# Moving each point's extra TensorE work from behind the maxima to between the scores and the maxima

## The chip, the cores and the metric

The kernel runs on one core of one Trainium2 chip. The metric is the device time of one execution in microseconds (us), shown as the median of three runs.

## What is computed

A batch of 32 sequences of 512 tokens and 256 channels goes through a parallel block: causal attention of 16 heads of 16 channels with ALiBi slopes, and a mixture of 8 experts with top-2 routing and a capacity of 80 tokens for each expert and sequence.

```python
xn = layernorm(x)
q, k, v = split(xn @ w_attn.T)                    # 16 heads of 16
att = softmax(q @ k.T / 4 + slopes * rel, masked where rel > 0)
attn = (att @ v) @ w_proj.T
probs = softmax(xn @ Wr); top 2 of 8 experts, each keeps its first 80 tokens of a sequence
h = relu(buf @ W1 + b1); y = h @ W2 + b2          # for each expert
out = x + attn + sum over the two experts of (y * prob)
```

## The kernel before

There are three phases, one after the other: attention (with the layernorm, the projections and the router's logits), routing, and the experts. Only the attention phase is touched.

The attention phase takes the 32 sequences in 32 **turns** (`run_turns`: turn 0, a loop over turns 1 to 29, turn 30 without the normalisation of a later sequence, turn 31 also without the next sequence's front work). A turn has 24 **points** k: 8 pairs of heads times 3 units r = k mod 3 (`UNITS`). The queue of each engine is written out by hand, point by point, and the engines meet only through semaphores.

At point k of turn i TensorE (PE) does three things:

- **S_k**, `scores(pr, r)`, L909 to L925: the transposed scores of pair k // 3, with keys on partitions. ScalarE (ACT) turns them into exponentials (`exps`, L750) and counts `exp_done`. In the points of pair 0 the masks are added by small matmuls (L922).
- **M_k**, `score_maxima(*head, r)`, L883 to L902: the scores of the pair that is four ahead (`LEAD`), the other way round, with the mask added by small matmuls (L898). VectorE (DVE) reduces them to row maxima (`maximum`, L585) and counts `m_done`.
- **P_k**, `piece(...)`, L953 to L976: one piece of other work. Every point of a middle turn has one. In turn they are, from k = 0: `turn_y` (L950), `qk` (L799), `weighted_sums` part 0 (L940), `qk`, sums part 1, `qk`, `turn_y`, `qk`, sums 0, `values` (L799), sums 1, `values`, `turn_y`, `transpose_y` (L814), sums 0, `transpose_y`, sums 1, `project` (L799), `turn_y`, `project`, sums 0, `transpose_x` (L814), sums 1, `transpose_x`.

At four points (k = 2, 8, 14, 20) `turn_c` (L906) transposes the negated maxima ahead of S_k. At k = 4 `router` (L836) makes the next sequence's logits in a spare corner of the PSUM slot that M_4 uses.

**Where results go.** S and M share three PSUM slots of two banks in a ring, in the order S_0, M_0, S_1, M_1, and so on. So S_k has to wait until DVE has read M_(k-2) (`m_done`, L989), and M_k until ACT has read S_(k-1) (`exp_done`, L997). The pieces with `ps_m` as output (`qk`, `values`, `project` and the transposes) share one bank: each waits until the one before it has been taken out by ACT or DVE. Sums and `turn_y` share the bank `ps_y`, and the sums of a new group of heads wait for `normalise` (DVE, L606 and L608).

**VectorE's order** at point k (`turn`, L671 to L680) is fixed: first `evacuate`, which takes out the result of the piece at point k - 1 (`low_qk` L573 at k = 2, 4, 6, 8; `normalise` at 1, 7, 13, 19; `keep_yt` at 16; `add_input` L625 at 18 and 20; `keep_xt` L561 at 0), then `maximum` of M_k, then at k = 5, 11, 17, 23 `negate` (L595, L598), then `between`: `statistics` (L527) at 5, 6, 9, 10, `guess` (L534 to L545) at 10, `scale_x` (L554) at 14 to 17, `w_amax` (L665) at 21 and 22.

```python
evacuate(i, k, first, front)
if head:
    maximum(*head, r)
    if r == UNITS - 1 and head[1] % 2 == 1:
        negate(head[0], head[1] // 2)
between(i, k, norm)
```

GpSimd (POOL) masks the exponentials of each group's second pair (`mask`, L484), splits `x` and `y` into two halves, and does the square root. SyncE's queue (SP) issues the transfers.

Of the kernel before, what the change touches and what calls it, by code (L numbers as in the profile page):

```python
# [85 lines left out]
def attention_phase(nc, top, x, waT, wpT, wr, w1, w2, c_krows, c_ident, c_ident32, c_maskT, xhl_dram, acc_dram,  # L86
# [7 lines left out]
    with ExitStack() as ctx:  # L94
# [6 lines left out]
        def sem(name):  # L101
            return top.enter_context(nc.semaphore(name))
# [172 lines left out]
        exp_done = sem("exp_done")  # L275
# [27 lines left out]
        ROUTER_AT = 4  # L303
# [9 lines left out]
        def pair_ahead(i, pr, front):  # L313

            if pr + LEAD < PAIRS:
                return i, pr + LEAD
            return (i + 1, pr + LEAD - PAIRS) if front else None
# [13 lines left out]
        with nc.Block() as block:  # L331
# [462 lines left out]
            def _(pe):  # L794
# [22 lines left out]
                def transpose_x(b, part, has_y):  # L817

                    if part:
                        pe.wait_ge(xt_hi, b + 1)  # L820
                    elif has_y:
                        pe.wait_ge(p_kept, 2 * (b - 3) + 2)
                    elif not first_batch(b):
                        pe.wait_ge(v_kept, 2 * b)
                    pe.wait_ge(xhl_split, 2 * b + part + 1)
                    transpose_rows(xhl[:, :, part]).then_inc(t_ready, 1)

                def router(b):

                    pe.wait_ge(xt_hi, b + 1)  # L830
                    pe.wait_ge(xt_lo, b + 1)
                    for j in range(NT):
                        at = 2 * P + j * 2 * E
                        for n in range(2 * NC):
                            part, c = n // NC, n % NC
                            last = pe.matmul(units[:, M_SLOT[ROUTER_AT % UNITS], 0, at:at + 2 * E],  # L836
                                             xT[:, part, c, j * P:(j + 1) * P],
                                             wrs[:, c].rearrange("p l e -> p (l e)"), start=(n == 0),
                                             stop=(n == 2 * NC - 1), skip_group_check=True)
                    last.then_inc(r_ready, 1)  # L840

                def qk(b, n):

                    h, is_k = n // 2, n % 2
                    if n == 0:
                        pe.wait_ge(xt_hi, b + 1)
                        pe.wait_ge(xt_lo, b + 1)
                    else:
                        pe.wait_ge(qk_lo, 4 * b + n)
                    at = is_k * C + h * P  # L850
                    products(ps_m[:], lambda l, c: wa[:, l, c, at:at + P], lambda r, c: xT[:, r, c, :]).then_inc(qk_ready, 1)

                def values(b, n):

                    if n:
                        pe.wait_ge(v_kept, 2 * b + 1)
                    else:
                        pe.wait_ge(qk_lo, 4 * b + 4)
                    row_products(lambda l, c, j: xT[:, l, c, (2 * n + j) * P:(2 * n + j + 1) * P],
                                 lambda r, c: wa[:, r, c, 2 * C:3 * C]).then_inc(v_ready, 1)  # L860

                def transpose_y(b, part, front):

                    if part:
                        pe.wait_ge(yt_hi, b + 1)
                    elif front:
                        pe.wait_ge(v_kept, 2 * (b + 2) + 2)
                    else:
                        pe.wait_ge(p_kept, 2 * b)
                    pe.wait_ge(y_split, 2 * b + part + 1)  # L870
                    transpose_rows(y_hl[:, part]).then_inc(yt_ready, 1)

                def project(b, n):

                    if n:
                        pe.wait_ge(p_kept, 2 * b + 1)
                    else:
                        pe.wait_ge(yt_hi, b + 1)
                        pe.wait_ge(yt_lo, b + 1)
                    row_products(lambda l, c, j: yT[:, l, c, (2 * n + j) * P:(2 * n + j + 1) * P],  # L880
                                 lambda r, c: wp[:, r, c, :]).then_inc(p_ready, 1)
# [27 lines left out]
                def scores(pr, r):  # L909

                    for kt in SCORE_TILES[r]:
                        at, size = P_OFF[kt] - r * T, T - kt * P
                        for s in range(2):
                            rows = slice(64 * s, 64 * s + K_SCORES)
                            last = pe.matmul(units[:, S_SLOT[r], s, at:at + size], k_st[rows, pr, kt * P:(kt + 1) * P],  # L915
                                             q_st[rows, pr, kt * P:T], start=True, stop=pr > 0, skip_group_check=True)
                        if pr == 0:

                            for half, n in ((0, P // 2), (1, P)):
                                for s in range(2):  # L920
                                    rows = slice(64 * s, 64 * s + 64)
                                    last = pe.matmul(units[:, S_SLOT[r], s, at:at + n], maskT[rows, 1, half],  # L922
                                                     maskT[rows, 0, half, 0:n], start=False, stop=(half == 1),
                                                     skip_group_check=True)
                    last.then_inc(st_ready, 1)  # L925
# [20 lines left out]
                def turn_y(b, g):  # L946

                    pe.wait_ge(y_kept, 4 * b + g + 1)
                    for j in range(NT):
                        last = pe.transpose(ps_y[:, j * P:(j + 1) * P], y_sums[:, j * P:(j + 1) * P], ident32[:])  # L950
                    last.then_inc(y_turned, 1)

                def piece(i, k, first, norm, front):  # L953

                    if front:
                        if k in Q_K_AT:
                            qk(i + 1, Q_K_AT.index(k))
                        if k in VALUES_AT:
                            values(i + 1, VALUES_AT.index(k))
                    if not first:  # L960
                        if k in Y_TURNED_AT:
                            transpose_y(i - 1, Y_TURNED_AT.index(k), front)
                        if k in PROJECT_AT:
                            project(i - 1, PROJECT_AT.index(k))
                    if norm and k in X_TURNED_AT:
                        transpose_x(i + 2, X_TURNED_AT.index(k), not first)
                    for g in range(NG):
                        late = g == NG - 1
                        b = i - 1 if late else i
                        if not (late and first) and k in (SUMS_AT[g], SUMS_AT[g] + 2):  # L970
                            weighted_sums(b, g, (k - SUMS_AT[g]) // 2)
                        over = SUMS_AT[g] + 4
                        if over < POINTS and k == over and not (late and first):
                            turn_y(b, g)
                        if over >= POINTS and k == over - POINTS and not first:
                            turn_y(i - 1, g)  # L976

                def turn(i, first=False, norm=True, front=True):
                    for k in range(POINTS):
                        pr, r = k // UNITS, k % UNITS  # L980
                        head, turned = pair_ahead(i, pr, front), turned_c(i, k, front)
                        before = POINTS * i + k
                        if k == ROUTER_AT and front:
                            pe.wait_ge(exp_done, before)
                            router(i + 1)
                        if r == 0 and pr % 2 == 0:
                            pe.wait_ge(c_in[pr // 2], 64 * (i + 1))
                        if head or k == POINTS - LEAD * UNITS or k == POINTS - LEAD * UNITS + 1:
                            pe.wait_ge(m_done, before + LEAD * UNITS - 1)  # L989
                        if not head:  # L990
                            pe.wait_ge(exp_done, before - 2)
                        if turned:
                            turn_c(*turned)
                        scores(pr, r)
                        if head:
                            if k or not first:
                                pe.wait_ge(exp_done, before)  # L997
                            score_maxima(*head, r)
                        piece(i, k, first, norm, front)

                transpose_x(0, 0, False)
                transpose_x(0, 1, False)
# [743 lines left out]
```

## Time and profile before

| | |
|---|---|
| three runs, median (lowest to highest) | 2704.0 us (2700.26 to 2706.85) |
| the profiled execution: its time; span in the trace | 2700.85 us; 2699.1 us |
| busy, share of the span: PE, DVE, ACT, POOL | 88%, 70%, 61%, 34% |
| turn 0 starts; turn 31 starts; routing phase starts | 83.83 us; 1458.9 us; about 1513 us |
| a middle turn, start to start | 44.43 us |

A row of the timeline gives the start in us from the span's start, the busy time, the engine, the line, the operation and how many instructions are merged in it; the bracket at its end is the idle time before it and what ended it. PE's weight loads have rows of their own (PEld). A matmul's end is modelled, and successive rows overlap by 0.05 to 0.2 us, so what a group costs its engine is better read from its start to the start of the next. The busy share of PE therefore looks higher than its work is.

### The profile page before, as it was taken

To read this page: it belongs to the slowest core of one execution; us is meant where nothing else is said; L and a number is where in the kernel's file an instruction comes from. 1 tells how busy PE (TensorE), PEld (TensorE's weight loads), DVE (VectorE), ACT (ScalarE), POOL (GpSimd) and SP (SyncE) were. 2 spreads that over 40 slices of the span, in tenths; PEclk is the share of its full clock that TensorE was granted. 3 is DMA by queue.
4 is the path that set the end of the run, shared out by engine and by line. 5 is a ranking of instruction groups with operands and counts; after the bars stand their busy time and mean duration, and the time that the engine had idled before them with its cause. 6 is when DMAs were issued, how large, how long until landed. Compare 5 with 4: busy or idle time off the path is not lost. (4 is left out here: it accounts for less than half of the span.)

```text
span 2699.1 us, 77883 instructions
## 1 busy us (share of the span) xinstructions
PE 2372.2 (88%) x27524; PEld 1529.3 (57%) x27524; DVE 1900.5 (70%) x3399; ACT 1651.5 (61%) x2455; POOL 923.6 (34%) x1447
## 2 busy tenths in 40 slices
PE   2799999999999999999999219999999999999991
PEld 1355555555555555555554107777777777777771
DVE  3889999998999999999897584455455554555542
ACT  1466767666666666666667336666656665665660
POOL 2244444444445454444443100031322222222224
PEclk9899999999999999999999659999999999999996
DMA  2334343434343434343432451143433343333434
GB/s 88 106 123 141 117 143 115 146 116 144 115 146 116 149 109 150 111 147 111 152 112 96 160 171 61 54 127 126 123 111 120 120 124 115 119 118 116 129 91 142
DMA packets 261507, 329.42 MB, mean 122 GB/s; under 512 B 36138, under 2 KB 217946, under 8 KB 261210
## 3 DMA queue, kind: packets, MB, share of 16 engines
q1 hardware_dynamic: 249060, 293.70, 33.5%
q0 software_dynamic: 12288, 33.57, 4.3%
q8 instruction: 104, 1.70, 0.3%
q14 instruction: 55, 0.45, 0.1%
HBM read 204.41 MB, written 121.63 MB: 121 GB/s over the span
## 5 line engine op out<-in xcount | busy, mean ns | idle before, releaser
L750 ACT ACTIVATE probs<-units,scales 128x1024 f32<-128x1024 f32 (+1 forms) x768 | 736.6, 968 | 242.3 <-PE units L915 205.8
L585 DVE TENSOR_REDUCE maxima<-units 128x2 f32<-128x768 f32 (+3 forms) x1024 | 812.1, 818 | 92.1 <-PE units L898 91.7
L1410 POOL DMA_INDIRECT yg<-y_scratch,rows_q x256 | 271.6, 1061 | 895.9 <-DMA y_scratch<-yo 481.1
L484 POOL TENSOR_SCALAR_AFFINE_SELECT probs<-probs 128x512 f32<-128x512 f32 x512 | 315.8, 635 | 605.8 <-ACT probs L750 600.8
L1450 ACT ACTIVATE relu<-ps_h,b1s,scales 128x320 f32<-128x320 f32 x512 | 316.2, 618 | 309.0 <-PE ps_h L1588 306.7
L1588 PE MATMUL ps_h<-xb,w1s 128*128 128x320 f16 x3072 | 503.0, 300 | 1.1 <-DVE xb L1475 0.7
L1601 PE MATMUL ps_o<-w2s,hs 128*128 128x256 f16 x3072 | 420.5, 273 | 7.7 <-DVE yo L1502 7.7
L1492 DVE TENSOR_TENSOR hs<-relu,hs 128x640 f16<-128x640 f32 x256 | 209.4, 824 | 304.1 <-ACT hs L1450 304.0
L1588 PEld LDWEIGHTS ps_h<-xb,w1s 128*128 128x128 f16 x3072 | 295.4, 98 | 103.3 <-ACT hs L1450 1.1
L1601 PEld LDWEIGHTS ps_o<-w2s,hs 128*128 128x128 f16 x3072 | 299.0, 98 | 75.3 <-DVE yo L1502 11.4
L940 PE MATMUL ps_y<-probs,v_ones 128*32 128x512 f32 (+3 forms) x4096 | 329.9, 439 | 6.1 <-DVE y_nrm L608 6.0
L892 PE MATMUL units<-k_st,q_st 51*128 51x384 f16 (+3 forms) x2048 | 285.8, 301 | 49.8 <-ACT probs L750 43.6
L1450 ACT ACTIVATE hs<-ps_h,b1s,scales 128x320 f16<-128x320 f32 x512 | 311.9, 609 | 0.0
L915 PE MATMUL units<-q_st,k_st 53*128 53x512 f16 (+3 forms) x2048 | 275.8, 304 | 4.9 <-DMA q_st<-c_rows 4.1
L898 PEld LDWEIGHTS units<-maskT 64*128 64x128 bf16 x4096 | 182.6, 95 | 78.6 <-issue 1.4
L1571 PE MATMUL ps_x<-place,xg 128*128 128x320 f16 x1024 | 163.3, 303 | 57.1 <-DMA xg<-xhl_scratch 49.6
L1514 DVE SCALAR_TENSOR_TENSOR spare<-yg,weight,spare 128x256 f32<-128x256 f32 x256 | 106.9, 480 | 149.8 <-DMA spare<-acc_scratch 113.9
L799 PE MATMUL ps_m<-xT,wa 128*128 128x512 f16 x768 | 192.6, 388 | 20.6 <-DVE xT L561 13.6
L898 PE MATMUL units<-maskT 64*128 64x64 bf16 x4096 | 202.2, 189 | 0.0
L915 PEld LDWEIGHTS units<-q_st,k_st 53*128 53x128 f16 x2048 | 80.9, 93 | 184.4 <-issue 123.5
L940 PEld LDWEIGHTS ps_y<-probs,v_ones 128*32 128x32 f32 x4096 | 112.2, 109 | 117.5 <-issue 83.8
L892 PEld LDWEIGHTS units<-k_st,q_st 51*128 51x128 f16 x2048 | 99.3, 94 | 116.8 <-ACT probs L750 104.7
(142 smaller groups left out, 2737.0 us busy)
## 6 DMA issues: line engine op xcount, KB each, us to landing
qk_scratch<-qk_rows SPq DMA_DIRECT2D x128, 256.0 KB, 2.3
xg<-xhl_scratch SPq DMA_DIRECT2D x64, 512.0 KB, 3.9
q_st<-qk_scratch SPq DMA_DIRECT2D x256, 96.0 KB, 2.2
k_st<-qk_scratch SPq DMA_DIRECT2D x256, 96.0 KB, 2.2
xin<-x SPq DMA_DIRECT2D x32, 512.0 KB, 4.2
xhl_scratch<-xhl SPq DMA_DIRECT2D x32, 512.0 KB, 2.6
qk_scratch<-qk_rows SPq DMA_DIRECT2D x128, 128.0 KB, 2.0
w_share<-w SPq DMA_DIRECT2D x64, 256.0 KB, 5.0
```

Source lines behind the costliest of these rows:

```text
L484: pool.affine_select(out=own, in_=own, pattern=[[0, HPG], [1, P]], compare_op=ALU.is_ge, fill=0.0, base=0, channel_multiplier=-1).then_inc ...
L585: last = dve.tensor_reduce(maxima[:, g % 2, :, at_q:at_q + 1].rearrange("p s o -> p (s o)"), units[:, M_SLOT[r], :, at:at + n], AX.X, ALU.max)
L750: act.activation(probs[:, g % 2, 2 * jj:2 * jj + 2, r * T:r * T + size], units[:, S_SLOT[r], :, 0:size], ACT.Exp, scale=sc(S_INV)).then_in ...
L892: pe.matmul(units[:, M_SLOT[r], s, at:at + n], q_st[rows, pr, qt * P:n], k_st[rows, pr, 0:n], start=True, stop=False, skip_group_check=True)
L898: last = pe.matmul(units[:, M_SLOT[r], s, key:key + P // 2], maskT[rows, 0, half], maskT[rows, 1, half, half * (P // 2):(half + 1) * (P // ...
L915: last = pe.matmul(units[:, S_SLOT[r], s, at:at + size], k_st[rows, pr, kt * P:(kt + 1) * P], q_st[rows, pr, kt * P:T], start=True, stop=p ...
L940: last = pe.matmul(ps_y[32 * j:32 * j + 32, kt * P:T], v_ones[:, kt, g * HPG + j, :], probs[:, g % 2, j, P_OFF[kt]:P_OFF[kt] + T - kt * P] ...
L1410: pool.indirect_dma_start(yg[:, k, j], None, y_dram[odd], bass.IndirectOffsetOnAxis(ap=rows_q[:, k, bb, j:j + 1], axis=0)).then_inc(yg_lan ...
L1450: last = act.activation(dst, ps_h[:, k % H_BANKS, 0:GS], ACT.Relu, bias=b1s[:, e, m:m + 1], scale=sc(UP_SC))
L1492: dve.tensor_tensor(hs[:, half, 1, at:at + 2], relu[:, at:at + 2], hs[:, half, 0, at:at + 2], ALU.subtract).then_inc(h_lo, 1)
L1588: last = pe.matmul(ps_h[:, k % H_BANKS, 0:GS], w1s[:, l, c, e, at:at + P], xb[:, r, c, e].rearrange("p b s -> p (b s)"), start=(n == 0), s ...
L1601: last = pe.matmul(ps_o[:, t, 0:C], hs[:, half, l, k, lo:hi], w2s[:, r, half * MH + k, e], start=(half == 0 and k == 0 and n == 0), stop=( ...
```

## The change

Within each point PE does S_k, P_k, M_k in place of S_k, M_k, P_k. The wait for `exp_done` goes with M_k. At k = 4 the router moves from ahead of S_4 to between P_4 and M_4. The other engines' queues are as they were.

```diff
                         before = POINTS * i + k
-                        if k == ROUTER_AT and front:
-                            pe.wait_ge(exp_done, before)
-                            router(i + 1)
                         if r == 0 and pr % 2 == 0:
                             pe.wait_ge(c_in[pr // 2], 64 * (i + 1))
...
                         scores(pr, r)
+
+                        piece(i, k, first, norm, front)
+                        if head and (k or not first):
+                            pe.wait_ge(exp_done, before)
+                        if k == ROUTER_AT and front:
+                            router(i + 1)
                         if head:
-                            if k or not first:
-                                pe.wait_ge(exp_done, before)
                             score_maxima(*head, r)
-                        piece(i, k, first, norm, front)
```

## Rows read from the trace of the kernel before

**Rows 1.** Busy time by stretch: one middle turn, the start-up, turn 0.

```profile
core 0: us, PE busy (x) PEld busy (x) DVE busy (x) ACT busy (x) POOL busy (x), PEclk, DMA share, GB/s
839.06:883.49 44.43, 41.87 (x543) 23.29 (x542) 40.26 (x76) 30.66 (x41) 20.29 (x38) 1.00 0.40 131
...
84.00:128.00 44.00, 37.63 (x460) 19.17 (x454) 35.29 (x64) 28.84 (x38) 16.12 (x34) 0.90 0.33 107
```

**Rows 2.** Waits from 200 to 1200 us: total us, times, longest.

```profile
PEld units L892 <- ACT probs L750: 71.3, 180, 0.8
...
DVE maxima L585 <- PE units L898: 51.8, 157, 0.6
```

**Rows 3.** Timeline of PE, points 4 to 7 and 20, 23 of that turn.

```profile
848.24 0.86 PE L940 MATMUL ps_y<-probs,v_ones 128*32 128x256 f32 x16
849.03 0.28 PE L915 MATMUL units<-q_st,k_st 53*128 53x256 f16 x2
849.35 0.39 PE L892 MATMUL units<-k_st,q_st 51*128 51x512 f16 x2
...
849.73 1.47 PE L799 MATMUL ps_m<-xT,wa 128*128 128x512 f16 x6
851.13 0.39 PE L915 MATMUL units<-q_st,k_st 53*128 53x512 f16 x2
851.36 0.33 PE L892 MATMUL units<-k_st,q_st 51*128 51x384 f16 x2
...
851.80 0.66 PE L950 MATMUL ps_y<-ident,y_sums 128*128 128x128 f32 x4
852.39 0.39 PE L915 MATMUL units<-q_st,k_st 53*128 53x384 f16 x4
852.99 0.28 PE L892 MATMUL units<-k_st,q_st 51*128 51x256 f16 x2 [0.21 <-ACT probs L750]
...
853.28 1.47 PE L799 MATMUL ps_m<-xT,wa 128*128 128x512 f16 x6
...
876.73 0.23 PE L906 MATMUL units<-ident,c_hl 128*32 128x128 f16 x1
876.89 0.28 PE L915 MATMUL units<-q_st,k_st 53*128 53x256 f16 x2
877.01 0.38 PE L892 MATMUL units<-k_st,q_st 51*128 51x512 f16 x2
...
877.39 1.71 PE L940 MATMUL ps_y<-probs,v_ones 128*32 128x512 f32 x16
...
882.93 0.62 PE L814 MATMUL ps_m<-ident,xhl 128*128 128x128 f16 x8
```

**Rows 4.** Timeline of DVE, points 5 to 7 and 10 of that turn.

```profile
849.91 1.23 DVE L585 TENSOR_REDUCE maxima<-units 128x2 f32<-128x1024 f32 x1 [0.24 <-PE units L898]
851.27 0.39 DVE L595 TENSOR_SCALAR c_hl<-maxima 128x16 f16<-128x16 f32 x1
...
852.16 0.42 DVE L527 BATCH_NORM_STATS2 stats<-xin 128x6 f32<-128x256 f32 x1
852.50 0.73 DVE L573 SCALAR_TENSOR_TENSOR qk_rows<-ps_m,scales,qk_rows 128x512 f16<-128x512 f32 x1
...
854.68 0.23 DVE L606 RECIPROCAL y_rec<-ps_y 128x16 f32<-128x16 f32 x1
...
855.35 0.68 DVE L585 TENSOR_REDUCE maxima<-units 128x2 f32<-128x512 f32 x1
...
860.59 0.42 DVE L527 BATCH_NORM_STATS2 stats<-xin 128x6 f32<-128x256 f32 x1
...
862.98 1.21 DVE L585 TENSOR_REDUCE maxima<-units 128x2 f32<-128x1024 f32 x1
```

**Rows 5.** Timeline of POOL beside the second stretch of DVE above.

```profile
861.23 1.81 POOL L484 TENSOR_SCALAR_AFFINE_SELECT probs<-probs 128x512 f32<-128x512 f32 x3 [1.69 <-ACT probs L750]
```

**Rows 6.** Timeline of DVE at the start, with POOL not running.

```profile
40.38 0.17 DVE L543 TENSOR_SCALAR rstd<-rstd 128x4 uint32<-128x4 uint32 x1
```

## The prediction

> **What bounds the kernel now.** I read the busy shares by stretch first, then the waits, then the timeline of one turn. Only the attention phase is edited; it is 32 turns, of which a middle one lasts 44.43 us [rows 1]. In it neither PE nor DVE is far from full: DVE is busy for 40.26 us, and PE, counted from start to start, has about 40.2 us of work, which I add up from [rows 3]:
>
> - S: 0.23 us for r = 0 (851.13 to 851.36), 0.12 for r = 2 (876.89 to 877.01), and 0.23 for r = 1 by the first; eight of each, 4.6, and 0.3 for the masks of pair 0 (an estimate).
> - M: 0.44 (851.36 to 851.80), 0.27 (852.99 to 853.28, less a little) and 0.38 (849.35 to 849.73); eight of each, 8.7.
> - Pieces: eight long ones on `ps_m` at 1.40 (849.73 to 851.13), 11.2; sums at 1.64 (1.71 busy less the overlap) and 0.79 (848.24 to 849.03), four of each, 9.7; `turn_y` 0.59, four, 2.4; transposes 0.56 (0.62 busy less the overlap), four, 2.2.
> - `turn_c` 0.16 (876.73 to 876.89), four, 0.6; the router 0.5 (sixteen tiny matmuls, an estimate).
>
> So PE waits for 44.43 - 40.2 = 4.2 us in a turn. The largest part is M_k waiting for ACT's exponential of S_(k-1): PE's weight loads sat idle ahead of L892 for 71.3 us over 180 times in 1000 us, which is 22.5 turns, so 3.2 us in a turn gross [rows 2]. Point 7 shows one: S_7 starts at 852.39 and M_7 at 852.99, 0.60 later where 0.23 would do [rows 3]. DVE in turn waits for M: 51.8 us in those 1000, 2.3 in a turn [rows 2]. Two engines with 40 us of work each, in a turn of 44.4: what counts is how far each may run ahead of the other.
>
> **What the change takes away.** M_k now has P_k ahead of it, so the exponential of S_(k-1) gets one piece more, 0.56 to 1.64 us, to be ready. The waits of M seen in the turn are at most 0.8 us each [rows 2], so nearly all of them go. That is worth up to about 2.5 us in a turn (3.2 gross, less 0.1 or so each for a load that was idle without holding PE up).
>
> **What it adds.** No instruction is added and none dropped; on PE the kinds of neighbours are the same (every S and M still borders a piece), so its 40.2 us stay. The move costs through DVE's fixed order. S_k waits for DVE's maximum of M_(k-2), and P_k for the evacuation of P_(k-2), which DVE does in point k - 1, behind maximum k - 2. Until now, from the start of M_(k-2) to that of P_k, PE had M, P_(k-2), S, M, P_(k-1), S, M to do. After it, it has only M_(k-2), S, P_(k-1), M_(k-1), S_k: one piece and one M less, 0.8 to 1.9 us. For S_k the cover shrinks by one piece. DVE cannot run ahead, since M_k now stands at the very end of the point. The two engines go nearly in step, and each point costs about the longer of the two.
>
> So I go through the turn and look where DVE's chain from one M to the PE instruction that waits for it is longer than PE's own work between. DVE's prices [rows 4]: M's start to maximum's start 0.56 (849.35 in [rows 3] to 849.91), written 0.6; maximum 1.2 for r = 2 (1.21 busy at 862.98), the same for r = 0, which reads as many columns, 0.6 for r = 1 (0.68 busy); at k = 5 maximum plus its wait 1.36, then `negate` 0.89 (851.27 to 852.16); `statistics` or `scale_x` 0.33 (852.16 to 852.50); `low_qk` to the next `ps_m` piece 0.78 (852.50 to 853.28, [rows 3]), and the same for `add_input`, `keep_yt` and `keep_xt`, which read a bank of the same size; `normalise` 0.67 (854.68 to 855.35), 0.9 with its landing; `w_amax` 0.6, by the maximum of the same 512 columns; all of k = 10's `statistics` and `guess` 2.39 (860.59 to 862.98). A wait is the chain less the cover:
>
> - P_7 (`qk`), from M_5: 0.56 + 1.36 + 0.89 + 0.34 + 0.78 = 3.93, against M_5 0.38, S_6 0.23, P_6 0.59, M_6 0.44, S_7 0.23 = 1.87. **2.0 us.** Before, P_5 (1.40) and M_7 (0.27) also lay in between, and `low_qk` was just in time.
> - S_11 and S_13, from M_9, across `guess`: 0.6 + 1.2 + 0.33 + 0.6 + 2.39 + 1.2 + 0.2 = 6.5, against 4.9 (M_9 0.44, S 0.23, P_10 0.79, M 0.27, S 0.12, P_11 1.40, M 0.38, S 0.23, P_12 0.59, M_12 0.44). **1.6 us.**
> - S_14 and the sums P_14, which need `normalise` behind maximum 12: from maximum 11's start 1.2 + 0.4 + 1.2 + 0.9 = 3.7, against 2.7. **1.0 us.**
> - S_16, S_17, P_17 (`project`), from M_14: 0.6 + 1.2 + 0.33 + 1.2 + 0.33 + 0.78 = 4.4, against 3.0. **1.4 us.**
> - S_19, P_19 (`project`), from M_17: 0.56 + 1.2 + 0.3 + 0.33 + 0.78 = 3.2, against 1.87. **1.3 us.**
> - S_23, S_0, P_1 (`qk`, which needs `keep_xt`), from M_21: 0.6 + 1.2 + 0.6 + 0.6 + 0.6 + 1.2 + 0.6 + 0.78 = 6.2, against 4.5. **1.7 us.**
> - P_5 and the sums P_8: 0.3 each, **0.6 us.**
>
> Together 9.6 us of waits where there are 4.2: a turn of 49.8 us, 5.4 longer. At all other points I put the waits at nothing, and PE's own work is the cover.
>
> **The low bound of the sum.** Two prices contain POOL's masks. `guess` and `negate` are tiny, and yet L543 takes 0.17 us when POOL rests [rows 6], while the stretch 860.59 to 862.98 lies over a run of masks on POOL from 861.23 to 863.04 [rows 5]. In the new order the masks may fall elsewhere. With 0.3 for `negate` and 1.3 for the pair at k = 10 the first two waits are 1.4 and 0.5, the sum 7.9, a turn 3.7 longer. The Trainium skill (SBUF — State Buffer, Who interferes with whom) says that VectorE in a two-port mode and GpSimd take turns at a shared pair of ports, whole instructions at a time; by that rule a free POOL gives the lower sum, a busy one the upper. I take 4.9 us, nearer the upper end, because masks that leave these places land beside other small work of DVE.
>
> **How many turns.** Turns 1 to 29 have everything. Turns 0, 30 and 31 lack part of the pieces or of the maxima; I count them as 1.5 together. 30.5 x 4.9 = 149 us. The profiled execution had 2700.85 us (1.75 of it outside its span), so it becomes 2850; the median of the runs shown lies 3.15 above it, hence **2853 us**. The same with 3.7 and 5.4: 2817 to 2869. Routing and experts are unchanged.
>
> **Transfers.** No issue changes its place in SP's queue. The rows of negated maxima (L375) and the stores of `qk_rows` follow DVE and ACT, so they come later by the same waits. The stack for S_0 hangs on `add_input` at k = 20; its delay is inside the chain that ends at P_1, so I price it at nothing more.
>
> **Rivals.**
>
> - *The waits on ACT go and nothing takes their place* (the faster side). DVE's queue would have to absorb the piece less of cover. It speaks for it that DVE waits 2.3 us in a turn for M [rows 2], so it has some slack; against it, that `low_qk` at 852.50 already ends as P_7 starts at 853.28 [rows 3, 4]. 30.5 x 2.5 = 76 us less: 2628 us. It decides from the point at which the four `ps_m` chains above are shorter than their cover. 5%.
> - *Only the `ps_m` chains bind* (P_7, P_17, P_19, P_1: 6.4 us), since `guess` and `normalise` shrink or are overtaken. A turn 2.2 longer: 67 us, 2771 us. 13%.
> - *The clock falls too.* PE runs at 1.00 of 2.4 GHz in the turns, but 0.90 in turn 0, where its busy share is 37.63 of 44 us [rows 1]; in the new turn the share is lower than today. At 0.90 all along, 40.2 us of work would take 4.5 more at most, 136 us on top: up to 2990 us. The Trainium skill (TensorE: Matmul & The Clock Gate, A second HAM failure mode: psum-queue depth-cycling) tells of a kernel whose short idle times between groups made the clock alternate; by that rule this is how it would go here. The middle turns at 1.00, with twelve or so short waits each, speak against it. 5%.
> - *The two kinds of wait cancel*, within 0.2%: the new waits would have to be 4.2 us. 2%.
> - My forecast, 2817 to 2869: 75%.
>
> **Numbers.** 0.2% (5 us) is about what a measurement of this kernel can tell from no change. Slower: 75 + 13 + 5 = 93%; the same 2%; faster 5%. Leaving out the faster side, the tie and most of the clock's case, the range is 2775 to 2895, which takes in the greater part of the second rival.
>
> **What would show each step.** In the changed profile a middle turn should last 48 to 50 us, all of them alike. Waits of PE's L892 for ACT should be all but gone; those of L915 for DVE's L585, and of L799 for L573, L625, L561 should make up 8 to 10 us in a turn, the largest, near 2 us or 1.4, ahead of the piece at k = 7. DVE should wait longer for L898, since it also idles: 40 of 49 us busy. The granted clock should stay 1.00. I am wrong if DVE's maximum of M_(k-2) is done well before S_k although it stands closer, or if the turn stays under 46 us.

## The result and the profile after

The changed kernel takes 2859.0 us (median of four runs, 2854.7 to 2864.3) against 2702.1 (also four; the three shown before had a median of 2704.0): 1.0581 times as long, 95% interval 1.0552 to 1.0610. Forecast were 2853 us and a range of 2775 to 2895. The profiled run is the longest of the four, so what follows adds up to 163 us and not to the 157 between the medians.

Where the time went, from the two traces (spans 2699.1 and 2862.5 us, 163.4 apart):

| stretch | before | after | longer by |
|---|---|---|---|
| start of turn 0 | 83.83 | 84.59 | 0.8 |
| turns 0 to 29 | 1333.1 | 1483.4 | 150.3 |
| turns 30, 31 and the end of the phase | 96.7 | 106.4 | 9.7 |
| routing and experts | 1185.4 | 1188.2 | 2.7 |

Of the 30 turns 26 last about 49.2 us (49.14 to 49.27) and four 50.8 to 50.9. The first part of the page now reads:

```profile
PE 2412.9 (84%) x27523; PEld 1508.7 (53%) x27524; DVE 1864.2 (65%) x3399; ACT 1663.8 (58%) x2455; POOL 923.7 (32%) x1447
```

Busy time by stretch, one ordinary turn and one long one (columns as in [rows 1]):

```profile
875.18:924.41 49.23, 42.74 (x540) 22.53 (x540) 39.09 (x76) 31.04 (x41) 20.26 (x38) 1.00 0.36 118
973.65:1024.53 50.88, 44.38 (x540) 22.77 (x541) 39.09 (x76) 31.04 (x41) 20.26 (x38) 0.97 0.35 114
```

The instructions are the same as in [rows 1], in a turn 4.8 us longer (the profile lists 540 matmuls for 543, of a program that issues the same). DVE is busy for 39.1 us where it was 40.3; why is said further down. Both engines wait more. The waits from 200 to 1200 us, which is 20.3 turns here and 22.5 before:

```profile
DVE maxima L585 <- PE units L898: 182.7, 162, 3.4
...
PEld units L892 <- ACT probs L750: 37.9, 81, 0.6
PE ps_m L799 <- DVE qk_rows L573: 28.4, 41, 1.1
...
PE ps_m L799 <- DVE acc L625: 22.1, 20, 1.1
...
PE ps_m L799 <- DVE xT L561: 19.9, 20, 1.0
PE units L915 <- DVE maxima L585: 18.7, 101, 0.2
...
PE ps_m L799 <- DVE yT L616: 14.5, 20, 0.7
```

DVE waits for maxima 9.0 us in a turn (182.7 / 20.3) where it was 2.3 [rows 2]. PE waits for DVE ahead of the pieces on `ps_m` 4.2 us in a turn (28.4 + 22.1 + 19.9 + 14.5 = 84.9 us), where before two such lines made 0.8. Ahead of the scores L915 DVE makes it wait another 0.9 (18.7 / 20.3). Before:

```profile
PE ps_m L799 <- DVE xT L561: 9.0, 23, 0.4
PE ps_m L799 <- DVE acc L625: 8.8, 23, 0.4
PE units L892 <- ACT probs L750: 27.9, 89, 0.6
```

The wait for ACT ahead of the maxima fell from 71.3 to 37.9 us of idle weight loading. Of matmul rows that wait for ACT there were 27.9 us, and none is left.

The largest single wait is where the forecast put it, ahead of the piece at k = 7, though the one at k = 19 is nearly as long. PE at points 5 to 7, to be held against [rows 3]:

```profile
837.58 1.47 PE L799 MATMUL ps_m<-xT,wa 128*128 128x512 f16 x6 [0.23 <-DVE qk_rows L573]
838.99 0.39 PE L892 MATMUL units<-k_st,q_st 51*128 51x512 f16 x2
...
839.27 0.38 PE L915 MATMUL units<-q_st,k_st 53*128 53x512 f16 x2
839.58 0.66 PE L950 MATMUL ps_y<-ident,y_sums 128*128 128x128 f32 x4
840.17 0.34 PE L892 MATMUL units<-k_st,q_st 51*128 51x384 f16 x2
...
840.83 0.39 PE L915 MATMUL units<-q_st,k_st 53*128 53x384 f16 x4
842.36 1.47 PE L799 MATMUL ps_m<-xT,wa 128*128 128x512 f16 x6 [1.13 <-DVE qk_rows L573]
```

and DVE beside it, to be held against [rows 4], with the row of ACT that takes out the other half of the same piece:

```profile
839.55 1.23 DVE L585 TENSOR_REDUCE maxima<-units 128x2 f32<-128x1024 f32 x1 [1.29 <-PE units L898]
840.91 0.17 DVE L595 TENSOR_SCALAR c_hl<-maxima 128x16 f16<-128x16 f32 x1
...
841.22 0.43 DVE L527 BATCH_NORM_STATS2 stats<-xin 128x6 f32<-128x256 f32 x1
841.56 0.73 DVE L573 SCALAR_TENSOR_TENSOR qk_rows<-ps_m,scales,qk_rows 128x512 f16<-128x512 f32 x1
...
839.09 0.69 ACT L723 ACTIVATE qk_rows<-ps_m,scales 128x512 f16<-128x512 f32 x1 [1.01 <-PE ps_m L799]
```

Read the two together. The qk piece of point 5 ends at about 838.99. ACT takes out its part until 839.78, and DVE's `low_qk`, which needs that, could follow. But maximum 5 stands ahead of it in DVE's queue, and its input, M_5, is only now being made. DVE idles 1.29 us, then does the maximum, `negate` and `statistics`, and reaches `low_qk` at 841.56, 1.8 us after ACT was done. The qk piece of point 7, which needs the bank, starts at 842.36, 0.80 later, after 1.13 us of waiting.

### The profile page after: what moved, and what is told of

It is laid out like the page before. It is cut to its first block and busy times, and to the rows that moved or that the text cites. A ratio compares the mean times of both kernels' runs of the same rounds, so it can differ in the third digit from the quotient of the medians.

```text
span 2862.5 us, 77882 instructions
## 1 busy us (share of the span) xinstructions
PE 2412.9 (84%) x27523; PEld 1508.7 (53%) x27524; DVE 1864.2 (65%) x3399; ACT 1663.8 (58%) x2455; POOL 923.7 (32%) x1447
## 5 line engine op out<-in xcount | busy, mean ns | idle before, releaser
L940 PE MATMUL ps_y<-probs,v_ones 128*32 128x512 f32 (+3 forms) x4096 | 337.2, 447 | 14.3 <-DVE y_nrm L608 14.3
L1601 PEld LDWEIGHTS ps_o<-w2s,hs 128*128 128x128 f16 x3072 | 298.8, 98 | 77.3 <-DVE yo L1502 13.5
L915 PE MATMUL units<-q_st,k_st 53*128 53x512 f16 (+3 forms) x2048 | 272.8, 301 | 51.0 <-DVE maxima L585 33.3
L799 PE MATMUL ps_m<-xT,wa 128*128 128x512 f16 x768 | 194.6, 391 | 80.6 <-DVE qk_rows L573 48.7
L723 ACT ACTIVATE qk_rows<-ps_m,scales 128x512 f16<-128x512 f32 x128 | 87.9, 687 | 149.1 <-PE ps_m L799 142.2
```

The source lines that it names most:

```text
L940: last = pe.matmul(ps_y[32 * j:32 * j + 32, kt * P:T], v_ones[:, kt, g * HPG + j, :], probs[:, g % 2, j, P_OFF[kt]:P_OFF[kt] + T - kt * P] ...
L1601: last = pe.matmul(ps_o[:, t, 0:C], hs[:, half, l, k, lo:hi], w2s[:, r, half * MH + k, e], start=(half == 0 and k == 0 and n == 0), stop=( ...
```

## The experiments

Ten kernels. Each time is the median; the ratio is to the kernel before on the same chip. Only e8's interval contains 1. "A middle turn" is its length in the trace, start to start; the kernel before has 44.43 and the changed one 49.23.

| run | us | ratio, 95% interval | a middle turn |
|---|---|---|---|
| e1_odd | 2826.0 | 1.0457 (1.0439 to 1.0474) | 48.47 |
| e2_even | 2794.6 | 1.0338 (1.0319 to 1.0356) | 47.05 |
| e3_light_old | 2639.2 | 0.9767 (0.9746 to 0.9788) | 42.57 |
| e4_light_new | 2712.6 | 1.0036 (1.0019 to 1.0052) | 45.02 |
| e5_one | 2722.5 | 1.0070 (1.0055 to 1.0086) | 45.17 |
| e6_evac_first | 2821.4 | 1.0443 (1.0426 to 1.0460) | 48.03 |
| e7_three | 2706.4 | 1.0019 (1.0009 to 1.0028) | 44.57 |
| e8_two | 2703.0 | 1.0002 (0.9993 to 1.0011) | 44.47 |
| e9_two_ahead | 2695.2 | 0.9962 (0.9948 to 0.9976) | 44.00 |
| e10_all_ahead | 2687.4 | 0.9939 (0.9926 to 0.9953) | 43.81 |

**e1_odd and e2_even: which points carry the loss.** The kernel before, changed at the points in `EARLY` alone; in e2_even that is `range(0, POINTS, 2)`.

```diff
+        EARLY = range(1, POINTS, 2)
...
-                        if k == ROUTER_AT and front:
+                        if k == ROUTER_AT and front and k not in EARLY:
...
                         scores(pr, r)
+                        if k in EARLY:
+                            piece(i, k, first, norm, front)
+                        if head and (k or not first):
+                            pe.wait_ge(exp_done, before)
+                        if k in EARLY and k == ROUTER_AT and front:
+                            router(i + 1)
                         if head:
-                            if k or not first:
-                                pe.wait_ge(exp_done, before)
                             score_maxima(*head, r)
-                        piece(i, k, first, norm, front)
+                        if k not in EARLY:
+                            piece(i, k, first, norm, front)
```

> Scores, piece, maxima at the odd points only; the even points keep scores, maxima, piece, and the router keeps its old place. Theory (the longer way round VectorE: an evacuation queued behind the maximum that the piece now precedes): all chains that end at a piece on ps_m start at odd points, so most of the loss stays. A middle turn of 47.8 to 48.5 us where the changed kernel has 49.2 and the kernel before 44.4; in all about 2810 to 2830 us. Rival (each swapped point costs the same, for instance by the new neighbours on TensorE): half of the loss, a turn of 46.8, about 2780 us.

> Scores, piece, maxima at the even points only, the router in its new place. Theory: a turn of 45.0 to 46.0 us, about 2720 to 2750 us, with waits for ScalarE ahead of the maxima left at the odd points. Rival of equal shares: 46.8, about 2780 us.

The odd points came out as expected, the even ones did not: 2795 us, 45 us above the upper end, and a turn of 47.05 for 45.0 to 46.0. A turn is 4.04 us longer with the odd points swapped and 2.62 with the even, 6.66 together, but only 4.80 with all. A fixed price for each swap would give both halves the same and add up, so that rival is out. My partition was wrong too: I had given the even points only the chains that begin there. In e2 the odd point's maxima follow its scores at once, so the late M_k, S, M_(k+1) stand together and the scores of point k + 2 have one piece between, as in the full change. Its waits from 200 to 1200 us show it at the points with `turn_c`, the `normalise` chains and `keep_xt`:

```profile
PE ps_m L800 <- DVE xT L562: 14.8, 21, 0.7
PE ps_y L941 <- DVE y_nrm L609: 14.6, 42, 0.5
PE units L907 <- DVE maxima L586: 14.5, 21, 0.7
```

A smaller part of e2's time is no wait. In its profiled run, the longest of its four, six of the 30 turns last 48.6 to 48.7 us, because the granted clock is 0.50 for some 3 us; that makes 10 us of its 2803.

**e3_light_old and e4_light_new: is it VectorE's time?** Each maximum reads half of its columns and the exponentials' scale is a constant, so the attention's values are others; only the times are used. In both:

```diff
-                                                 units[:, M_SLOT[r], :, at:at + n], AX.X, ALU.max)
+                                                 units[:, M_SLOT[r], :, at:at + n // 2], AX.X, ALU.max)
...
-                                   scale=sc(S_INV)).then_inc(exp_done, 1)
+                                   scale=1e-8).then_inc(exp_done, 1)
```

> The order before, but each maximum reads only the first half of its columns and the exponentials are taken at a scale of 1e-8 in place of the computed one, so the attention's values are others. VectorE loses about 12 us of work in a turn. Theory: TensorE's waits for VectorE go, those for ScalarE stay; a turn of about 42.9 us, in all about 2655 us.

> The changed order with the same lighter maxima (half of the columns, exponentials at a scale of 1e-8). Theory: VectorE's chains shrink by 0.3 to 1.1 us each, so the loss against the old order with light maxima is 1 to 2 us in a turn in place of 4.8: a turn of 44 to 45 us, about 2690 to 2715 us. Rival (the loss comes from TensorE's own order or clock): the loss stays near 4.8 us in a turn, about 2800 us.

The loss fell from 157 us to 73.4 (2712.6 - 2639.2), from 4.80 us in a turn to 2.45. TensorE's instructions and their order are the same in e4 and in the changed kernel, so about half of the loss hangs on how long VectorE's maxima take, and that half is not the order on TensorE in itself. It fell less than expected (1 to 2 us); e3 was also faster than expected (42.57 us a turn for 42.9, 2639 us for 2655). What is left in e4 is mostly the wait for the evacuations, 70.8 us in 22.2 turns, 3.2 in a turn:

```profile
PE ps_m L799 <- DVE acc L625: 20.4, 23, 0.9
PE ps_m L799 <- DVE qk_rows L573: 20.2, 22, 0.9
PE ps_m L799 <- DVE xT L561: 18.3, 22, 0.8
PE ps_m L799 <- DVE yT L616: 11.9, 22, 0.5
...
DVE maxima L585 <- PE units L898: 299.4, 312, 2.0
```

VectorE has time to spare in e4: it idles 13.5 us in a turn (299.4 / 22.2) ahead of its maxima, waiting for M. PE still waits for its evacuations, because a cheap maximum has to wait for M as well before the evacuation behind it can start. It is not VectorE's total work that counts, but what stands in its queue behind a late M.

**e5_one: one chain alone.** The router stays in its old place.

```diff
+        EARLY = (5,)
```

> The order before, with scores, piece, maxima at the one point k = 5. Theory: the chain that starts at the maxima of point 5 (maximum 1.2, negate 0.3 to 0.9, statistics 0.3, low_qk 0.8, with 0.6 ahead) meets a cover of 2.1 us in place of 3.5, so the qk piece at point 7 waits 1.2 to 1.8 us; the waits for ScalarE at points 5 and 7 (0.6 us) go. A turn of 45.0 to 45.7 us, in all 2722 to 2743 us. Rival (a swap costs only where many stand in a row): no change, 2703 us.

2722.5 us and a turn of 45.17, 0.74 longer: as the theory has it, at its lower end. The wait is where it should be:

```profile
865.08 0.39 PE L916 MATMUL units<-q_st,k_st 53*128 53x384 f16 x4 [0.25 <-DVE maxima L586]
865.30 0.27 PE L893 MATMUL units<-k_st,q_st 51*128 51x256 f16 x2
...
866.60 0.61 PE L800 MATMUL ps_m<-xT,wa 128*128 128x512 f16 x2 [0.96 <-DVE qk_rows L574]
```

0.25 and 0.96 us, 1.2 together, less the 0.6 that waited for ACT before. One swap at one point costs 20 us in the kernel.

**e6_evac_first: the queue behind the maximum.** The changed kernel, with VectorE's order edited:

```diff
-                        evacuate(i, k, first, front)
+                        if k == 0:
+                            evacuate(i, k, first, front)
                         if head:
                             maximum(*head, r)
-                            if r == UNITS - 1 and head[1] % 2 == 1:
-                                negate(head[0], head[1] // 2)
+                        if k < POINTS - 1:
+                            evacuate(i, k + 1, first, front)
+                        if head and r == UNITS - 1 and head[1] % 2 == 1:
+                            negate(head[0], head[1] // 2)
                         between(i, k, norm)
```

> The changed kernel, and VectorE does the evacuation of the piece at point k directly after maximum k, ahead of negate, statistics, guess, scale_x and w_amax of the same point (but for the one at the end of a turn). The same instructions. Theory: the chain to the qk piece at point 7 loses 0.6 us, those to the project pieces at 17 and 19 lose 0.3 and 0.6 us, and these waits fall from 1.2, 0.8 and 1.2 us to about 0.6, 0.5 and 0.6; the small work now stands ahead of the next maximum, so the waits of the scores grow a little. A turn of 48.0 to 48.7 us in place of 49.2, in all 2822 to 2843 us. Rival (only the lateness of the maxima for the scores two points on counts, not what stands ahead of an evacuation): 49.2 us, about 2859 us, or more.

2821.4 us, 38 less than the changed kernel and just below the expected 2822 to 2843, and a turn of 48.03 in place of 49.23. VectorE at point 5 and TensorE at point 7:

```profile
820.05 1.23 DVE L585 TENSOR_REDUCE maxima<-units 128x2 f32<-128x1024 f32 x1 [1.29 <-PE units L901]
821.19 0.74 DVE L573 SCALAR_TENSOR_TENSOR qk_rows<-ps_m,scales,qk_rows 128x512 f16<-128x512 f32 x1
821.85 0.17 DVE L595 TENSOR_SCALAR c_hl<-maxima 128x16 f16<-128x16 f32 x1
```

```profile
821.34 0.39 PE L918 MATMUL units<-q_st,k_st 53*128 53x384 f16 x4
821.99 1.47 PE L802 MATMUL ps_m<-xT,wa 128*128 128x512 f16 x6 [0.26 <-DVE qk_rows L573]
```

`low_qk` now follows the maximum directly and the wait at point 7 is 0.26 where it was 1.13. The maximum still waits 1.29 us for M_5. So what stood between the maximum and the evacuation was part of the loss: taking it away brings back, net, a quarter (1.20 of 4.80 us). The rest this run does not split. `keep_xt` was left where it stood, and the wait for it at point 1 stays at 1.0 us (20.9 us in 21 times), while the small work that moved makes other waits a little longer (the sums' for `normalise` from 8.5 us to 15.6, `turn_c`'s for the maxima from 11.7 to 15.9, in 1000 us).

**e7_three and e8_two: is any swap worth it?** `EARLY = (4, 7, 13)` with the router in its new place, and `EARLY = (7, 13)`.

> The order before, with scores, piece, maxima at points 4, 7 and 13, the router in its new place. At 7 and 13 the maxima wait 0.35 us each for ScalarE, and no long VectorE chain starts there; at 4 VectorE is waiting for the maxima anyhow. Theory: a turn of 43.9 to 44.4 us, 2687 to 2703 us. Rival (any swap costs): 2710 us or more.

> The order before, with scores, piece, maxima at points 7 and 13 alone. Theory: a turn of 44.0 to 44.4 us, 2690 to 2703 us. Rival (any swap costs): 2710 us or more.

No gain, and 4 us lost with point 4: e7 missed its range (2687 to 2703) by 3 us, e8 lies at the upper end of its own. The waits for ACT did fall in e7, but P_7 now stands ahead of M_7 and has lost M_7 as cover, and `low_qk` was just in time before. In e7, from 200 to 1200 us:

```profile
PE units L893 <- ACT probs L751: 19.5, 45, 0.6
PE ps_m L800 <- DVE qk_rows L574: 15.5, 22, 0.7
```

27.9 us of matmuls waiting for ACT became 19.5, 15.5 us of waiting for `low_qk` came in, and `turn_c`'s wait for the maxima grew from 7.5 us to 12.9. I had looked only at chains that start at a late M, not at the piece that starts early. The rival's 2710 us was not reached either.

**e9_two_ahead and e10_all_ahead: the same rule used on the kernel before.** The old order on TensorE. In e9 the first `add_input` goes ahead of point 17's small work and `keep_xt` ahead of point 23's; in e10 every evacuation does (`AHEAD = range(1, POINTS)`).

```diff
+        AHEAD = (18,)
...
-                        if k == 0:
+                        if k == 0 and first:
                             keep_xt(i + 1)
...
-                        evacuate(i, k, first, front)
+                        if k not in AHEAD:
+                            evacuate(i, k, first, front)
                         if head:
                             maximum(*head, r)
-                            if r == UNITS - 1 and head[1] % 2 == 1:
-                                negate(head[0], head[1] // 2)
+                        if k + 1 in AHEAD:
+                            evacuate(i, k + 1, first, front)
+                        if k == POINTS - 1 and norm:
+                            keep_xt(i + 2)
+                        if head and r == UNITS - 1 and head[1] % 2 == 1:
+                            negate(head[0], head[1] // 2)
                         between(i, k, norm)
```

> TensorE's order as before; VectorE takes two evacuations directly after the maximum ahead of them: keep_xt ahead of negate and w_amax's fold at the end of point 23, and the first add_input ahead of negate and scale_x of point 17. The same instructions. Theory (an evacuation queued behind small work makes the next ps_m piece late): the waits ahead of the qk piece at point 1 (0.39 us) and the project piece at point 19 (0.38 us) go, the rest stays. A turn of 43.6 to 44.1 us in place of 44.4, in all 2680 to 2693 us. Rival (other waits take their place): 44.4, 2703 us.

> TensorE's order as before; VectorE takes every evacuation directly after the maximum ahead of it and ahead of the small work. Theory: as with two of them, 2680 to 2700 us; at the other points the small work now delays the next maximum, which costs a little where the scores wait for it. Rival: the small work delays the maxima more than it helps, over 2703 us.

Both are faster than the kernel before and the changed one. e9's turn of 44.00 us lies in its range, its 2695 us 2 above it; e10 is within its own, 17 us below the kernel before. In e9 the waits at points 1 and 19 are gone; a part came back at point 2, ahead of `turn_c` (its wait for the maxima grew from 7.5 us to 13.5). Of the 0.77 us removed, 0.43 was won:

```profile
1009.58 1.47 PE L805 MATMUL ps_m<-xT,wa 128*128 128x512 f16 x6
1011.31 0.23 PE L912 MATMUL units<-ident,c_hl 128*32 128x128 f16 x1 [0.26 <-DVE maxima L586]
```

## Why the prediction was right, and where its sizes were off

**PE's own work stays.** Right. A swapped point spends its time differently (S_6 0.31 us, 839.27 to 839.58, where it was 0.23; M_5 0.28, 838.99 to 839.27, where it was 0.38), but the sum of S and M is the same. 49.23 less 40.2 leaves 9.0 us of waits in a turn. The forecast said 7.9 to 9.6.

**The waits one by one.** Each measured wait is the distance between starts less the same distance without a wait (the waits printed in the rows are shorter, and many small ones are not printed at all; they alone would make 6 us in a turn):

| chain | forecast, upper and lower | measured |
|---|---|---|
| P_7 | 2.0, 1.4 | 0.30 + 1.22 = 1.5 |
| S_11, S_13 | 1.6, 0.5 | 0.34 + 0.39 = 0.7 |
| S_14, P_14 | 1.0 | 0.75 + 0.31 = 1.1 |
| S_16, S_17, P_17 | 1.4 | 0.34 + 0.23 + 0.79 = 1.4 |
| S_19, P_19 | 1.3 | 0.30 + 1.19 = 1.5 |
| S_22 to P_1 | 1.7 | 0.33 + 0.18 + 0.31 + 1.08 = 1.9 |
| P_5, P_8 | 0.6 | 0.29 + 0.25 = 0.5 |

The sum is 8.6; the other 0.4 of 9.0 is small differences that I do not place. The forecast called the wait ahead of P_7 the largest, near 2 us or 1.4. By itself it is 1.22, and the one ahead of P_19 is 1.19; the largest chain is the one that ends at P_1.

**The waits for ACT.** Right in kind: no matmul row waits for ACT any more. "All but gone" was too much for the weight loads, of whose idle time half (37.9 of 71.3 us, in 81 places for 180) is left.

**Mis-sized: `negate` and `guess`.** Both prices held time in which POOL worked beside them. I took a value nearer the upper bound, on the argument that masks which leave these places would land beside other small work. They left, and they landed nowhere that counts. In the changed kernel VectorE and POOL have:

```profile
851.07 0.42 DVE L527 BATCH_NORM_STATS2 stats<-xin 128x6 f32<-128x256 f32 x1
...
852.21 0.17 DVE L543 TENSOR_SCALAR rstd<-rstd 128x4 uint32<-128x4 uint32 x1
...
852.58 1.23 DVE L585 TENSOR_REDUCE maxima<-units 128x2 f32<-128x1024 f32 x1
...
839.13 0.63 POOL L484 TENSOR_SCALAR_AFFINE_SELECT probs<-probs 128x512 f32<-128x512 f32 x1
844.64 1.04 POOL L474 CAST y_hl<-y_nrm 128x1024 f16<-128x1024 f32 x1 [4.88 <-DVE y_nrm L608]
...
850.33 1.81 POOL L484 TENSOR_SCALAR_AFFINE_SELECT probs<-probs 128x512 f32<-128x512 f32 x3 [1.45 <-ACT probs L750]
```

The pair at k = 10 takes 1.51 us (851.07 to 852.58), not 2.39, and `negate` 0.31 (840.91 to 841.22), not 0.89: POOL rests from 839.76 to 844.64, and its masks end at 852.14, as L543 begins. In the kernel before it was not only masks that ran beside `negate`:

```profile
851.69 0.55 DVE L598 SCALAR_TENSOR_TENSOR c_hl<-maxima,c_hl 128x16 f16<-128x16 f32 x1
...
850.59 1.04 POOL L496 COPY v_ones<-v_next 128x1024 f32<-128x1024 f32 x1
851.58 0.63 POOL L484 TENSOR_SCALAR_AFFINE_SELECT probs<-probs 128x512 f32<-128x512 f32 x1
```

Of VectorE's other work only `scale_x` shows a difference, 488 ns in the mean for 476 (from 400 to 1200 us). So the first two chains lie near their lower bounds (1.5 for 1.4, 0.7 for 0.5), and the reason for leaving the lower sum (3.7 us a turn) for 4.9 was wrong.

**What was luck.** A middle turn is 4.80 us longer, close to 4.9, because the first two chains came out 0.3 above their lower bounds, those at 19 and at 22 to 1 were 0.2 longer each, and 0.4 has no place in any chain. None of this was in the argument for 4.9.

**The clock** was a rival at 5%, and a small part of it came true. In four of 30 turns one piece ran at the lower level: in three the sums of point 14 took 3.1 to 3.2 us in place of 1.64, in the fourth the `project` piece at point 19 took 2.67 in place of 1.41. The PE rows of one, and the granted clock over this piece in a long and in an ordinary turn:

```profile
1003.37 0.23 PE L906 MATMUL units<-ident,c_hl 128*32 128x128 f16 x1 [0.59 <-DVE maxima L585]
...
1004.05 3.18 PE L940 MATMUL ps_y<-probs,v_ones 128*32 128x512 f32 x16 [0.24 <-DVE y_nrm L608]
```

```profile
1004.05:1007.16 3.11, 3.11 (x16) 0.71 (x17) 0.45 (x1) 0.68 (x2) 0.69 (x4) 0.51 0.01 2
856.35:857.99 1.64, 1.64 (x16) 0.47 (x17) 0.45 (x1) 0.68 (x2) 0.69 (x4) 1.00 0.01 1
```

0.51 is the lower level, 1.2 GHz. Four times 1.6 us is 6.5 us of the 163 between the two traces. The same two waits (0.59 and 0.24) stand ahead of this piece in the ordinary turn too, so they alone do not decide. Among turns 0 to 29 the kernel before has no long turn, e2_even has six and e6_evac_first one. The three other runs of the changed kernel have no trace; two of the four show a granted clock of 0.958 to 0.959 over the whole run and last 2862 and 2864 us, two 0.964 to 0.965 and 2855 and 2856. How much of the median is the clock is therefore not known.

**Mis-sized: the partial turns.** I counted 30.5 times 4.9, with 7 us for the three partial turns. In the traces turns 1 to 29 gave 29 times 4.80, 139 us, and 6.5 for the clock; turn 0 gave 4.6, and turns 30 and 31 with the end of the phase 9.7, together twice what I allowed. The start gave 0.8 and routing and experts, put at nothing, 2.7. This makes 163 us for a forecast of 149, and 2864 us for 2850. The median of the four runs is 5 us lower and hides a part of it.

**The rivals.** That the waits on ACT go and nothing takes their place was refuted by the result, and in e5 at a single point. That only the `ps_m` chains bind was refuted by the S_14, P_14 and S_11, S_13 rows of the table.

## What to carry to other kernels

In a ring of buffers between engines with fixed queues, as here, the order of an engine's work within a step decides whom its slack protects. Moving a producer to the end of its step takes that step's other work from the cover of its consumer, and of everything queued behind the consumer. Before such a move, take the consumer's queue item by item from the late product to the next thing that waits, and hold that chain against the producer's own work in between. And take out a scarce bank before doing small work that nobody waits for: in e10 that alone, on the old order of TensorE, gave 17 us.

## What the runs showed that I had not expected

The small operations of VectorE in `negate` and `guess` (L595, L598, L543) took 0.39 to 0.55 us where POOL's masks or its copy ran beside them, and 0.17 where POOL rested. That effect was in the bounds, but the new order removed it at both places. The fall of the granted clock to its lower level for about 3 us in four of 30 otherwise equal turns was not expected, and these runs do not say what set it off: at point 14 the same waits stood ahead of the piece in turns with the fall and without it.
